# Second graph layer: one tile's MLP rows, transposes and logits in the same turn of TensorE

## What was changed

A tile's transposes and logits move from the turn of tile t+3 into that of tile t+2, where its MLP rows are computed. On TensorE the transposes go in two halves of four around `tr1` (the clearing of the sums and the transposes of the next mean), and the logits follow, each half waiting for its own copy. The logits are written to `CNT`, the bank of the first half of the transposes, where they had `B6`; so the first half now waits until VectorE has copied the logits of the tile before. VectorE still copies logits three turns behind. ScalarE does Gelu and the copies of the transposes in one step and issues the store of the MLP rows after the copies. TensorE and ScalarE have two drain turns where they had three.

```diff
@@ VectorE, logits @@
-  ... B6[:, 0:NE]), "lg")
+  ... CNT[:, 0:NE]), "lg")
@@ ScalarE @@
-                def hiddenT(t):
+                def hidden(t):
+                    PQ2.wait(e, "t1", t, 1)
+                    e.wait_ge(d_sth, t * 16 + OPENED)
+                    for b in range(2):
+                        PG2.wait(e, f"h{b}", t)
+                        AG2.done(e.activation(Hb[:, b * 512:b * 512 + 512], pb[4 + b][:], ACT.Gelu), f"g{b}")
                     PL2.wait(e, "lg", t, 1)
                     for b in range(2):
                         PQ2.wait(e, f"t{b}", t)
                         AH2.done(e.activation(HT[:, b * 4:b * 4 + 4, :].rearrange("p j t -> p (j t)"),
                                               (CNT, B7)[b][:], ACT.Copy), f"e{b}")
-
-                def hid(t):
-                    PQ2.wait(e, "t1", t, 1)
-                    e.wait_ge(d_sth, t * 16 + OPENED)
-                    for b in range(2):
-                        PG2.wait(e, f"h{b}", t)
-                        AG2.done(e.activation(Hb[:, b * 512:b * 512 + 512], pb[4 + b][:], ACT.Gelu), f"g{b}")
-                    AG2.wait(e, "g1", t)
                     e.dma_start(hx_d[rows(t), 0:HID], Hb).then_inc(d_sth, 16)
...
-                part(e, t, 3, hiddenT)
-                part(e, t, 2, hid)
+                part(e, t, 2, hidden)
                 part(e, t, 1, store)
-            for t in range(TILES + 3):
+            for t in range(TILES + 2):
@@ TensorE @@
                 def trx(t):
                     VX2.wait(e, "xf", t)
-                    VL2.wait(e, "lg", t, 2)
                     PX2.done(transposes(B6, C, m_t), "tr")
...
-                def hiddenT(t):
-                    for b in range(2):
-                        AG2.wait(e, f"g{b}", t)
...
+                def hiddenT(t, b):
+                    if b == 0:
+                        VL2.wait(e, "lg", t, 1)
+                    AG2.wait(e, f"g{b}", t)
+                    if isinstance(t, int):
+                        AH2.wait(e, f"e{b}", t, 1)
+                    for q in range(4):
+                        ins = e.transpose((CNT, B7)[b][:, q * P:(q + 1) * P], Hb[:, (b * 4 + q) * P:(b * 4 + q + 1) * P], ident[:])
+                    PQ2.done(ins, f"t{b}")
...
                 def logits(t):
-                    AH2.wait(e, "e1", t)
-                    if isinstance(t, int):
-                        VL2.wait(e, "lg", t, 1)
-                    PL2.done(matmuls(e, B6[:, 0:NE], [(HT[:, j, :], fwg[:, j, :]) for j in range(HJ)] + [(ones3[:], fbg)]), "lg")
+                    for j in range(HJ):
+                        if j % 4 == 0:
+                            AH2.wait(e, f"e{j // 4}", t)
+                        e.matmul(CNT[:, 0:NE], HT[:, j, :], fwg[:, j, :], start=(j == 0), stop=False)
+                    PL2.done(e.matmul(CNT[:, 0:NE], ones3[:], fbg, start=False, stop=True), "lg")
...
-                    with e.If(t.base > 2):
+                    with e.If(t.base > 1):
                         trx(t - 2)
-                        hiddenT(t - 3)
                         out2(t - 1)
                         hidden(t - 2)
-                        logits(t - 3)
+                        hiddenT(t - 2, 0)
                         tr1(t)
...
+                        hiddenT(t - 2, 1)
+                        logits(t - 2)
...
-            for t in range(TILES, TILES + 3):
+            for t in range(TILES, TILES + 2):
                 finish2(t)
```

More of the change, by code:

```diff
@@ L1098, in logits @@
                     PL2.wait(e, "lg", t)
-                    VL2.done(e.tensor_copy(LG[:, bass.ds(tile(e, t), 1), :].rearrange("p a e -> p (a e)"), B6[:, 0:NE]), "lg")
+                    VL2.done(e.tensor_copy(LG[:, bass.ds(tile(e, t), 1), :].rearrange("p a e -> p (a e)"), CNT[:, 0:NE]), "lg")
                 if isinstance(t, int):
@@ L1646, in hidden @@
                                  f"h{b}")
-                def hiddenT(t):
-                    for b in range(2):
-                        AG2.wait(e, f"g{b}", t)
-                        if isinstance(t, int):
[L1652 to L1655, removed]
-                def logits(t):
-                    AH2.wait(e, "e1", t)
-                    if isinstance(t, int):
-                        VL2.wait(e, "lg", t, 1)
-                    PL2.done(matmuls(e, B6[:, 0:NE], [(HT[:, j, :], fwg[:, j, :]) for j in range(HJ)] + [(ones3[:], fbg)]), "lg")
+                def hiddenT(t, b):
[7 more added lines that the diff above has]
+                    PQ2.done(ins, f"t{b}")
+                def logits(t):
+                    for j in range(HJ):
[3 more added lines that the diff above has]
+                    PL2.done(e.matmul(CNT[:, 0:NE], ones3[:], fbg, start=False, stop=True), "lg")
                 def tr1(t):
@@ L1671, in finish2 @@
                     part(e, t, 2, trx)
-                    part(e, t, 3, hiddenT)
                     part(e, t, 1, out2)
                     part(e, t, 2, hidden)
-                    part(e, t, 3, logits)
+                    part(e, t, 2, lambda t: hiddenT(t, 0))
                     part(e, t, 0, tr1)
-                else:
-                    t = Turn(e, t, (0, 1))
-                    with e.If(t.base > 2):
+                    part(e, t, 2, lambda t: hiddenT(t, 1))
+                    part(e, t, 2, logits)
+                else:
+                    t = Turn(e, t, (0, 1, 2))
+                    with e.If(t.base > 1):
                         trx(t - 2)
-                        hiddenT(t - 3)
                         out2(t - 1)
                         hidden(t - 2)
-                        logits(t - 3)
+                        hiddenT(t - 2, 0)
                         tr1(t)
-                    with e.If(t.base < 3):
-                        part(e, t, 2, trx)
+                        hiddenT(t - 2, 1)
+                        logits(t - 2)
+                    with e.If(t.base < 2):
                         part(e, t, 1, out2)
-                        part(e, t, 2, hidden)
                         tr1(t)
```

## The computation

```python
def _sage_conv(x, src, dst, Wl, bl, Wr):
    msg = x[src]
    agg = segment_sum(msg, dst)
    mean = agg / jnp.maximum(cnt, 1.0)[:, None]
    return mean @ Wl.T + bl + x @ Wr.T

h = relu(_sage_conv(xn, src, dst, W1l, b1, W1r))
x = x + _sage_conv(h, src, dst, W2l, b2, W2r) + mix(xn)
# expert stage
xf = layernorm(x)
H = gelu(xf @ W1 + b1)                  # 256 -> 1024
probs = softmax(H @ Wg + bg)            # 1024 -> 8
assign = argmax(probs)
x = x + probs[assign] * (H @ Wd[assign] + bd[assign])
```

## The kernel as it stood

| what | value |
|---|---|
| median of three runs | 2435.81 us (2434.6 to 2437.46) |
| the profiled execution | 2434.81 us, its span 2433.0 us |
| TensorE matmuls | 1926.0 us busy, 79% |
| VectorE | 1151.8 us busy, 47% |
| ScalarE | 548.8 us busy, 23% |
| GpSimd | 1669.8 us busy, 69% |
| gathers of the second layer, 782 on GpSimd | 742.2 us busy, 949 ns each |
| chain that ended last | PE 38%, GpSimd 26%, issue 14%, VectorE 11% |

### Profiler output for the unedited kernel

The page is one execution under the profiler, slowest core; times in us unless marked ns, Lnnn a source line. Parts: engine busy times, 40 slices in busy tenths (PEclk is TensorE's granted clock), DMA queues, the critical chain, the costliest instruction groups (busy, mean ns, idle before and its releaser), DMA issues.

```text
span 2433.0 us, 45610 instructions
## 1 busy us (share of the span) xinstructions
PE 1926.0 (79%) x9589; PEld 1190.5 (49%) x9590; DVE 1151.8 (47%) x3201; ACT 548.8 (23%) x1242; POOL 1669.8 (69%) x1773
## 2 busy tenths in 40 slices
PE   3799998888688888777899999877665543689998
PEld 2456555554455555543455555443332211378886
DVE  8545554443577777774554555433332221342221
ACT  6444443333122222221222222111110000101110
POOL 6777777777777777757767777777777777154442
PEclk9999999989899999988999999988776655689999
DMA  7444444444444444435545454545443333245551
GB/s 216 135 127 127 126 127 123 126 123 125 129 139 134 129 138 134 138 96 152 162 148 167 152 169 152 165 138 154 126 144 115 116 117 105 84 151 168 165 166 60
DMA packets 155000, 332.67 MB, mean 137 GB/s; under 512 B 34853, under 2 KB 89095, under 8 KB 154917
## 3 DMA queue, kind: packets, MB, share of 16 engines
q0 software_dynamic: 85824, 248.21, 34.7%
q10 hardware_dynamic: 42630, 58.35, 7.0%
q1 hardware_dynamic: 26466, 25.33, 3.4%
HBM read 273.97 MB, written 58.72 MB: 137 GB/s over the span
## 4 chain that ended last, share of the span: by engine, by line
PE 38%; POOL 26%; issue 14%; DVE 11%; DMA 4%; DVEq 3%; ACT 2%; POOLq 1%; ACTq 1%; SPq 0%
POOL big L701 25%; PE bank L540 13%; PE bank L1732 8%; PE bank L1498 7%; PE bank L1720 2%; DMA mbuf<-qT_d 2%; PE bank L1504 2%; PE bank L1654 1%; DVEq L474 1%; PE bank L1528 1%; PE bank L1523 1%; POOL big L711 1%; DVE m_s L1028 1%; DMA big<-hh_d,edges 1%; DVE bank L1022 1%
## 5 line engine op out<-in xcount | busy, mean ns | idle before, releaser
L701 POOL DMA_INDIRECT big<-hh_d,edges x782 | 742.2, 949 | 269.6 <-issue 230.5
L701 POOL DMA_INDIRECT big<-xh_d,edges x782 | 747.4, 956 | 244.8 <-issue 232.6
L1498 PE MATMUL bank<-big,S 128*128 x1960 | 591.1, 428 | 246.6 <-SPq L606 211.2
L900 DVE SCALAR_TENSOR_TENSOR S<-edges,tv,bank 128x512 f16<-128x512 f32 x490 | 365.5, 747 | 449.3 <-PE bank L1498 266.3
L1498 PEld LDWEIGHTS bank<-big,S 128*128 128x128 f16 x1960 | 204.6, 104 | 535.8 <-issue 395.6
L1496 PE MATMUL bank<-ones,S 128*128 128x1 f16 x980 | 166.4, 170 | 45.8 <-SPq L606 36.6
L540 PE MATMUL bank<-turned,x1T 128*128 128x512 f32 x392 | 195.1, 620 | 0.0
L722 POOL DMA_INDIRECT out_dram<-big,node_s x56 | 56.8, 1014 | 146.2 <-DVE big L1233 142.3
L1426 ACT ACTIVATE x1T<-bank 128x256 f32<-128x256 f32 x49 | 18.8, 383 | 530.3 <-PE bank L1504 530.3
L1496 PEld LDWEIGHTS bank<-ones,S 128*128 128x128 f16 x980 | 96.0, 98 | 60.1 <-SPq L606 45.8
L1233 DVE SCALAR_TENSOR_TENSOR big<-bank,prob_s,res 128x256 f32<-128x256 f32 x56 | 27.1, 484 | 180.7 <-PE bank L1734 180.7
(11 more groups left out here) (228 smaller groups left out, 2907.8 us busy)
## 6 DMA issues: line engine op xcount, KB each, us to landing
hx_d<-mbuf ACTq DMA_DIRECT2D x49, 512.0 KB
big<-xh_d,edges POOLq DMA_INDIRECT x782
big<-hh_d,edges POOLq DMA_INDIRECT x782
big<-in_fwd_dram SPq DMA_DIRECT2D x8, 1024.0 KB, 5.9
qT_d<-abuf ACTq DMA_DIRECT2D x49, 128.0 KB
hh_d<-HL ACTq DMA_DIRECT2D x49, 128.0 KB
mbuf<-qT_d ACTq DMA_DIRECT2D x49, 128.0 KB
hx_d<-res ACTq DMA_DIRECT2D x49, 128.0 KB
```

Source lines behind the costliest of these rows:

```text
L701: e.indirect_dma_start(G[:, r, n % SC, :], None, table, bass.IndirectOffsetOnAxis(ap=srcx[:, n:n + 1], axis=0)).then_inc(d_g[r], 16)
L900: VI.done(e.scalar_tensor_tensor(S[:, walk.u, :, :], dst[:, bass.ds(c * SC, SC)].unsqueeze(2).to_broadcast([P, SC, P]), tv[:, bass.ds(k, 1 ...
L1498: ins = e.matmul(AGG[:], S[:, walk.u, j, :], G[:, bass.ds(slot, 1), j, :].rearrange("p a c -> p (a c)"), start=False, stop=False, skip_gro ...
```

## Forecast, written ahead of the run

TensorE was taken to bound the kernel from about 1200 to 1500 us, GpSimd's gathers from then on. The sum was 2435.8 + 2 (turns) - 4.4 (drain) = 2433.4 us; predicted 2433 us, between 2424 and 2442 us.

## On the chip

Change in run time: +1.4%.

The kernel became slower: 2469.83 us (median of 7 runs, 2466.84 to 2475.4) against 2435.24 us (8 runs of the kernel before), a ratio of 1.0145 with a 95% interval of 1.0132 to 1.0158, so some 34.6 us. The prediction was 2433 us, and its range ended at 2442 us. The profiled execution after has a span of 2469.3 us, 36.3 us more than before.

The account below looks back on a forecast made before the run.

Parts of the forecast that it names:

- The old turn runs without holes, so interleaving gives nothing, and two small costs come, 0.15 us a turn: TensorE-bound stretch: transposes waiting for VectorE's logits copy, 0.1 us; second half of logits waiting for ScalarE, 0.05 us.
- VectorE is late, or the store of the MLP rows holds Gelu's buffer: 2446 us: Slower case: TensorE loses 0.5 us in each of 29 turns, gathers slip; slower by over 0.2% had chance 0.20.
- GpSimd's slack absorbs part: TensorE-bound stretch: of some 4 us lost over 29 turns, GpSimd's slack takes part, leaving +2 us.
- The drain gets 4.4 us shorter: After the last sum: the fourth turn goes, 5.6 us; transposes wait in the new last turn, 1.2 us; -4.4 us.

## Afterwards

### Why the prediction was wrong

**Main cause.** The change puts the transposes of a tile's MLP rows and its logits at the end of the turn in which the rows are made, right ahead of the next sums. That costs in two ways. First, the last thing TensorE's turn waits for is now a ScalarE result of that same turn, so the loop's end is no longer passed in the shadow of queued matmuls: empty time around the sums, over 27 turns in which TensorE sets the pace, rose from 11.3 to 27.6 us. With nothing late to wait for in the logits (the previous tile's, at the same place in the turn; their bank, the store of the MLP rows ahead of the copies and the third drain turn were put back with them) it was 11.9 us, those 27 turns took 370.8 us in place of 395.5 (before: 356.5), and the kernel 2454.7 us in place of 2469.8. Second, transposes, clearing and eight-column logits form one row of small matmuls, 3.6 us long where it was 2.6 us (1343.01 to 1345.57 us in a turn before), and the clock granted behind it falls to half: 13 of the 27 turns have their sums at half clock where one had, 116.5 us of sums where there were 96.8. With two dense matmuls put into that row, 6 turns were left; with the logits (the previous tile's) taken out of the row and put between the two rows of MLP matmuls, 2. The two ways are not independent: six of the 13 turns have the first kind of empty time right behind the row, and with the late wait gone none of those six was at half clock, and 7 turns in all. Both delays reach the end of the kernel because GpSimd's gathers stop when TensorE has not freed their slots: their last one starts 39.6 us later.

The clock by stretches of 1.5 us in the kernel after, columns as elsewhere (length, then busy time of TensorE's matmuls, weight loads, VectorE, ScalarE, GpSimd, then the granted clock):

```profile
1311.50:1313.00 1.50, 1.50 (x7) 0.73 (x6) 0.99 (x5) 0.07 (x1) 1.20 (x2) 1.00 0.41 123
1313.00:1314.50 1.50, 1.50 (x14) 1.11 (x11) 0.56 (x1) 1.04 (x3) 1.09 (x2) 1.00 0.35 107
1314.50:1316.00 1.50, 1.50 (x15) 1.50 (x14) 0.00 (x0) 0.97 (x2) 0.99 (x2) 1.00 0.57 186
1316.00:1317.50 1.50, 1.50 (x7) 0.51 (x6) 0.00 (x0) 0.00 (x0) 1.20 (x2) 0.78 1.03 365
1317.50:1319.00 1.50, 0.95 (x4) 0.40 (x4) 0.75 (x1) 0.00 (x0) 1.19 (x2) 0.50 0.54 174
1319.00:1320.50 1.50, 1.50 (x6) 0.51 (x5) 0.12 (x1) 0.00 (x0) 1.20 (x2) 0.59 0.43 120
1320.50:1322.00 1.50, 1.50 (x9) 0.92 (x7) 1.05 (x2) 0.38 (x1) 1.12 (x2) 1.00 0.40 117
```

Transposes, clearing and logits fill the stretches from 1312.73 to 1316.24 us; TensorE counts as busy throughout, and yet the clock goes from 1.00 to 0.50, from 2.4 to 1.2 GHz, as the sums begin, and is back at 1.00 from 1320.50 us on. The Trainium skill, page "TensorE: Matmul & The Clock Gate", section "What's actually happening", says that the clock's default state is the throttled one, that activity releases it, and that one sees two states, 1.2 and 2.4 GHz; the trace agrees in its two levels, 0.50 and 1.00.

**"The old turn runs without holes, so interleaving gives nothing, and two small costs come, 0.15 us a turn."** This is the step that failed: a turn became 1.44 us longer. Both costs were about as small as forecast where TensorE sets the pace: the logits with their late wait take 1.91 us where they took 1.85, and the wait for VectorE's copy held TensorE only once, in an earlier turn. But I priced a wait only by the time that the waiting matmul loses. What it costs is also what stands behind it in the instruction stream: between the end of ScalarE's last result and the next sums 2.05 to 2.31 us passed at a loop's end, in four kernels that differ in what they waited for and in how much work lay between (2.31 us after the change, 2.05 with the two dense matmuls, 2.19 with the previous tile's logits between the two rows of MLP matmuls, 2.27 with the clearing and the mean's transposes put last in the turn again). Over the six turns of each kernel that end with the loop it is 2.02 to 2.38 us. The trace's rows of TensorE's instruction stream (PEldq) show what fills it; these are of the changed kernel between 1342.3 and 1344.6 us, with the time of each in ns (lowest/median/highest) and its start:

```profile
L1684 PEldq COMPARE_BRANCH  x1: 210/210/210, 1342.4 to 1342.4; - x1
L1688 PEldq COMPARE_BRANCH  x1: 209/209/209, 1342.7 to 1342.7; - x1
L506 PEldq TENSOR_LOAD <-words x1: 833/833/833, 1343.1 to 1343.1; - x1
L511 PEldq FUSED_REGOPS  x1: 133/133/133, 1344.1 to 1344.1; - x1
L1489 PEldq EVENT_SEMAPHORE  x1: 51/51/51, 1344.3 to 1344.3; - x1
```

L1684 is the branch behind the logits, L1688 the loop, L506 the load of the word that describes the next five items, and L1489 the wait for the gathered rows. All of it runs only after ScalarE's copy has ended at 1342.26 us. Sums put ahead of the loop's end do not hide it: in the changed kernel the first item of the next pass starts 2.2 to 2.4 us after that result with no item in between, 3.0 to 3.3 with one, 4.4 with two and 5.6 to 5.7 with three. From one item on each adds about 1.3 us, while its four matmuls take 0.9 us at full clock. Before the change the result that the logits wait for was 6.8 us old when the sums began (1325.37 to 1332.19 us). I also took TensorE's order to be free, since no arithmetic was removed or added; but a turn went from 13.20 to 14.65 us, and half of that is the clock. That the profile before showed a clock of 1.00 there meant that there was something to lose. Nor did the old turn run wholly without holes: from 1166 to 1545 us TensorE stood 7.5 us ahead of sums and 11.3 us ahead of a turn's first transposes with nothing to wait for that the profile shows. This line, in the same view as GpSimd's 18.9 us, could have been read as a sign that the instruction stream was already near the engine's pace:

```profile
PE bank L1504 <- issue: 11.3, 23, 0.5
```

**"VectorE is late, or the store of the MLP rows holds Gelu's buffer: 2446 us."** The forecast of the other side named the wrong holder for most of the loss. VectorE's copy of the logits held TensorE's transposes once, for 10.1 us, in a turn in which VectorE also converts the experts' biases; before, that turn had a hole of 5.84 us behind the mean. Over that turn the sums' lag behind the kernel before grew from 2.6 to 9.4 us (tile 5 starts at 1175.25 where it was 1165.87); how much of this one reaches the end of the kernel is not shown. Gelu waited for nothing but TensorE's matmuls. What was right in it is the way on: what TensorE loses, the gathers lose.

**"GpSimd's slack absorbs part."** It absorbed little: GpSimd waited 60.5 us for the sums from 1166 to 1545 us, where it had waited 18.9 us.

**"The drain gets 4.4 us shorter."** It got 3.0 us shorter, 35.2 to 32.2 us from the last sum's start to the end of the last logits. The mechanism was right, and a third of the saving did not come: in the new last turn the two rows of MLP matmuls take 3.78 and 2.45 us, where in the last turn with such rows before they took 2.71 and 1.98 us.

**What stays open.** With the late wait of the logits gone the kernel was still some 22 us slower than before, and its sums at half clock account for 10.1 us of the 14.3 us left in the 27 turns. Two dense matmuls in that kernel's row brought the turns at half clock from 7 to 4 but cost more than they gave (2462.1 us), and no kernel with the transposes in their new place was free of both half clock and late waits. So the row's part is shown in direction, not in its full size, and why 7 of the 21 turns without a hole behind the row fell to half clock and the other 14 did not is open.

### What to carry to other kernels

When an engine sets the pace, look at where in its turn the last wait on a result of that same turn stands, and keep some 2 to 3 us of queued work between that wait and a loop's end, work that costs the instruction stream less time than the engine; a software pipeline that makes the result a turn earlier does this for nothing, and shortening it by a turn for the sake of the drain (3.0 us here) gives it away in every turn (1.44 us in each of 27). On TensorE keep small matmuls and transposes apart from each other with dense work between that the kernel has to do anyway (added matmuls cost 11.5 us and gave 5.7 us of sums back), and read the granted clock of short stretches before and after any reordering.

### What the runs showed of the hardware that was not expected

The granted clock fell to half with TensorE busy 1.50 us in every 1.50 us, as the rows from 1311.50 to 1317.50 us show: what came before was a row of transposes and of matmuls with eight columns, not an idle stretch. Half clock and holes partly stand in each other's place: at half clock four sums take 1.7 us, more than the 1.3 us that an item takes of the instruction stream, which so has time to catch up. In the kernel with the interleaving undone, eight loop ends fall inside the sums of a turn at half clock, and none of them shows a hole. So holes fell to 6.6 us in the kernel that had the most half clock (18 turns of 27), and rose to 42.2 us in the one that had nearly none (2). The reverse also occurs: a hole of 1.0 to 1.2 us right behind the row of small matmuls came ahead of half clock in six turns of six, and one of 1.1 to 1.3 us behind a row without the logits in none of six.
